# Cross-attention with a quantised FFN on one core: score matmuls issued by pairs of groups, with the lag, the engines' orders and the place of the weight preparation changed

## The edit

`WEIGHTS` goes from 8 to 12 and `LAG` from 4 to 5. TensorE takes two groups at a time: the bias matmuls of both, then the row and column matmuls of both. The column scores are now those of the batch before, with the groups of a pair exchanged. Before, they were three groups behind. The value product of a batch moves from the last group of the next step to the middle of the step after that, and the transposes of the weights go behind the last such product. The statistics and the reciprocal deviation of a pair of batches are taken one step earlier, into two buffers. ScalarE, VectorE and GpSimd get a new order within a step.

```diff
-        LEAD, LAG = 3, 4
+        LEAD, LAG = 3, 5
-        WEIGHTS = 8
+        WEIGHTS = 12
+        def turned_group(n):
+            return n + 1 - 2 * (n % 2)
 ...
 # TensorE
+                for half in range(2):
+                    rows = [NG * b + 2 * half + n for n in range(2)] if exists(j, p, NB) else []
+                    place = NG * (b - 1) + 2 * half
+                    places = [place, place + 1] if 1 <= b <= NB else []
+                    for s in places:
+                        c = turned_group(s)
+                        pe.wait_ge(maxed, c + 1)
+                        wait(pe, exped, s - 2)
+                        for t in range(NT):
+                            pe.matmul(col_scores[s % 3][:, t * S:(t + 1) * S],
+                                      neg_max[:, c % NG, t:t + 1].to_broadcast([P, P]),
+                                      ident_b[:, :], start=(t == 0), stop=False, skip_group_check=True)
+                    for n in range(2):
+                        if rows:
+                            wait(pe, maxed, rows[n] - 2)
 ...                        # 4 row matmuls of rows[n] by turns with 4 column matmuls of places[n]
+                    if half == 0 and exists(jo, po, NB):
 ...                        # value product of batch o = b - 2
+                    if half == 0 and is_batch(jo, po, NB - 1):
+                        turn_weights()
+                    if half == 1 and exists(jo, po, NB):
 ...                        # transposes of batch o
 # ScalarE, within step b
-                exponential(0); o_sb; k_parts; exponential(1); exponential(2); q_parts; exponential(3); y
+                exponential(0); exponential(1); q_parts; o_sb; k_parts; exponential(2); exponential(3); y
 # (exponential(n) is now that of place NG * (b - 1) + n)
 # VectorE, within step b
-                row_max(0); bn1; row_max(1); bn2; y_max; row_max(2); q_norm; row_max(3); weights; inv_sum; attn
+                row_max(0); row_max(1); inv_sum; attn; bn2; y_max; q_norm; row_max(2); bn1; row_max(3); weights
 # GpSimd, within step b
-                v_pad; rstd1; rstd2; k_parts; q_parts; h fill; x1
+                k_parts; q_parts; h fill; v_pad; x1; rstd2; rstd1 of the next pair
```

More of the change, by code:

```diff
@@ L97, in xattn_ffn_kernel @@
         ve1 = sb("ve1", [P, 2], F32)
-        rstd1 = sb("rstd1", [P, 2], F32)
+        rstd1 = sb("rstd1", [P, 2, 2], F32)
         bn2 = sb("bn2", [P, 2, 6], F32)
@@ L262, in wait_stack @@
                 eng.wait_ge(stacked[n % STACKS], 16 * (n // STACKS + 1))
-        LEAD, LAG = 3, 4
+        LEAD, LAG = 3, 5
         FILL = 8
-        WEIGHTS = 8
+        WEIGHTS = 12
         AHEAD = 2
-        WARM = {-2: (8, 0, 0, 0), -1: (12, 0, 0, 0), 0: (0, 2, 2, 3), 1: (2, 2, 1, 1)}
+        WARM = {-2: (8, 0), -1: (12, 0), 0: (0, 4), 1: (4, 2)}
         SCALE_WARM, QUANT_WARM, SPREAD_WARM = 16, 4, 18
@@ L372, in _, with rstd_of @@
             pool.wait_ge(w_filled, 1)
+            def rstd_of(m):
+                if m < NB // 2:
+                    pool.wait_ge(stats1, m + 1)
+                    pool.tensor_scalar(ve1[:, :], bn1[:, m % 2, 2:6:3], 1.0 / D, EPS, ALU.mult,
+                                       ALU.add).then_inc(var1, 1)
+                    pool.wait_ge(var1, m + 1)
+                    wait(pool, q_normed, 2 * (m - 1))
+                    pool.tensor_tensor(rstd1[:, m % 2, :], ve1[:, :], minus_half[:, :], ALU.pow).then_inc(rstd1_done, 1)
@@ L374, in step @@
             def step(j, p):
                 b = number(j, p)
[L377 to L386, removed]
@@ L388, in step @@
                 ja, pa = later(j, p, LEAD)
                 a = number(ja, pa)
[L390 to L408, removed]
@@ L426, in step @@
                     pool.wait_ge(h_filled, b - FILL + 1)
-                jr, pr = later(j, p, -2)
+                jv, pv = later(j, p, -1)
+                v = number(jv, pv)
+                if exists(jv, pv, NB):
+                    wait_load(pool, ctx_here, jv)
+                    wait(pool, pv_done, v - 1)
+                    vp = v_pad[:, pv].rearrange("k (u s) w -> k u s w", s=2)
+                    for s in range(2):
+                        pool.tensor_tensor(
+                            vp[:, :, s, s * DK:(s + 1) * DK],
+                            ctx_sb[:, v, :].rearrange("k (u s d) -> k u s d", s=2, d=DK)[:, :, s, :],
+                            ones_tile[:, 0:D // 2].rearrange("k (u d) -> k u d", d=DK), ALU.mult).then_inc(v_padded, 1)
+                jr, pr = later(j, p, -3)
                 r = number(jr, pr)
@@ L432, in step @@
                     pool.tensor_tensor(x1[:, r, :], x_sb[:, r, :], attn[:, pr, :], ALU.add).then_inc(x1_done, 1)
+                jc, pc = later(j, p, -5)
+                if pc == 0 and exists(jc, pc, NB):
+                    pool.wait_ge(stats2, jc + 1)
+                    pool.tensor_scalar(ve2[:, :], bn2[:, jc % 2, 2:6:3], 1.0 / D, EPS, ALU.mult,
+                                       ALU.add).then_inc(var2, 1)
+                    wait(pool, rstd2_done, 2 * jc)
+                    pool.tensor_scalar(neg_mean2[:, :], bn2[:, jc % 2, 1:5:3], -1.0, 0.0, ALU.mult,
+                                       ALU.add).then_inc(var2, 1)
+                    pool.wait_ge(var2, 2 * jc + 2)
+                    wait(pool, y_done, 2 * jc)
+                    pool.tensor_tensor(rstd2[:, :], ve2[:, :], minus_half[:, :], ALU.pow).then_inc(rstd2_done, 1)
+                    pool.wait_ge(rstd2_done, 2 * jc + 1)
+                    pool.tensor_tensor(shift2[:, :], neg_mean2[:, :], rstd2[:, :], ALU.mult).then_inc(rstd2_done, 1)
+                if pa == 1:
+                    rstd_of(ja + 1)
+            rstd_of(0)
             for_batches(pool, step)
@@ L472, in step, with exponential @@
                 n1 = number(j1, p1)
[L474 to L481, removed]
+                def exponential(n):
+                    s = NG * (b - 1) + n
+                    c = turned_group(s)
+                    if 1 <= b <= NB:
+                        act.wait_ge(col_scored, s + 1)
+                        wait(act, pv_done, c // NG - 1)
+                        act.activation(probs[:, c // NG % 2, c % NG, :], col_scores[s % 3], ACT.Exp,
                                        scale=SCALE).then_inc(exped, 1)
@@ L485, in step, with coarse_k @@
                 o = number(jo, po)
[L486 to L491, removed]
+                def coarse_k():
                     wait_load(act, ctx_here, ja)
@@ L497, in step @@
                         ACT.Copy).then_inc(k_hi, 1)
+                if b < 0 and exists(ja, pa, NB):
+                    coarse_k()
+                exponential(0)
                 exponential(1)
-                exponential(2)
                 if exists(ja, pa, NB):
@@ L506, in step @@
                         ACT.Copy).then_inc(q_hi, 1)
[L507 to L515, removed]
+                if exists(jo, po, NB):
+                    act.wait_ge(pv_done, o + 1)
+                    wait(act, r_turned, o)
+                    act.activation(o_sb[:, :, :].rearrange("r n q -> r (n q)"), o_ps[po], ACT.Copy).then_inc(o_copied, 1)
+                if is_batch(j, p, NB + 1):
                     act.wait_ge(w_turned, 1)
@@ L523, in step @@
                     act.activation(dn_row[:, :], d_row, ACT.Copy).then_inc(w_ready, 1)
+                if b >= 0 and exists(ja, pa, NB):
+                    coarse_k()
+                exponential(2)
+                exponential(3)
+                je, pe_ = later(j, p, -5)
+                e = number(je, pe_)
+                if exists(je, pe_, NB):
+                    act.wait_ge(rstd2_done, 2 * je + 2)
+                    act.activation(y[:, e, :], x1[:, e, :], ACT.Identity, scale=rstd2[:, pe_:pe_ + 1],
+                                   bias=shift2[:, pe_:pe_ + 1]).then_inc(y_done, 1)
                 if is_batch(j, p, WEIGHTS + 2):
@@ L602, in step @@
                 o = number(jo, po)
[L603 to L615, removed]
+                for half in range(2):
+                    if b in WARM:
+                        warm(WARM[b][half], psum[:, 7, :])
+                    rows = [NG * b + 2 * half + n for n in range(2)] if exists(j, p, NB) else []
+                    place = NG * (b - 1) + 2 * half
+                    places = [place, place + 1] if 1 <= b <= NB else []
+                    for s in places:
+                        c = turned_group(s)
+                        pe.wait_ge(maxed, c + 1)
+                        wait(pe, exped, s - 2)
@@ L616, in step @@
                         for t in range(NT):
-                            pe.matmul(bank[:, t * S:(t + 1) * S], neg_max[:, gs, t:t + 1].to_broadcast([P, P]),
+                            pe.matmul(col_scores[s % 3][:, t * S:(t + 1) * S],
+                                      neg_max[:, c % NG, t:t + 1].to_broadcast([P, P]),
```

(91 more changed lines are left out.)

## The program it belongs to

```python
x = x + xattn(layernorm(x), ctx, ctx)      # softmax(q k^T / sqrt(8)) v, 16 heads; k = v = ctx
x = x + ffn(layernorm(x))                  # below
# ffn: xq = fake_quant(x); h = silu(xq @ Wg.T) * (xq @ Wu.T); h = fake_quant(h); h @ Wd.T
# fake_quant of an activation: scale = sigmoid(clip) * max(|all of x|) / 127
# the weights are fake-quantised too, with one scale per row
```

## Baseline

| what | value |
|---|---|
| time, median of 2 runs | 215.06 us (214.73 to 215.4) |
| profiled execution | 214.7 us, span 212.9 us, mean granted clock 0.942 |
| busy in the span | PE 179.8 us (84%), VectorE 174.7 (82%), ScalarE 147.4 (69%), GpSimd 138.1 (65%) |
| the 128 row maxima | first starts at 9.8 us, last at 151.1 us |
| busy from 100 to 120 us | PE 18.74, VectorE 19.20, ScalarE 14.74, GpSimd 15.51 us |
| granted clock, stretches of 20 us | 1.00 to 40 us, 0.79 from 40 to 60, 0.95 from 60 to 80, then 1.00 |
| means from 100 to 134 us on VectorE | row maximum 681 ns, `q_norm` 512, `attn` 292, `inv_sum` 244; once in two batches: both `bn` 425 and 422, `y_max` 403 |

### Profiler output for the unedited kernel

The page is one execution under the profiler, slowest core; times in us unless marked ns, Lnnn a source line. Parts: engine busy times, 40 slices in busy tenths (PEclk is TensorE's granted clock), DMA queues, the critical chain, the costliest instruction groups (busy, mean ns, idle before and its releaser), DMA issues.

```text
span 212.9 us, 7513 instructions
## 1 busy us (share of the span) xinstructions
PE 179.8 (84%) x2884; PEld 119.6 (56%) x2886; DVE 174.7 (82%) x348; ACT 147.4 (69%) x311; POOL 138.1 (65%) x300
## 2 busy tenths in 40 slices
PE   4999999992999988889999899999977965684970
PEld 1357776761677655557676676677753523132860
DVE  3378898865869999999999889898733599996894
ACT  3347796791568666778677778787856999925950
POOL 7764787882678968888786797864312466520882
PEclk9999999998569999999999999999999999998575
DMA  4354467974223543443646443321000000000265
GB/s 148 79 137 108 102 116 118 128 126 100 49 48 82 77 100 63 96 100 76 107 92 83 102 96 58 74 55 28 5 0 0 3 0 0 0 0 3 63 183 150
DMA packets 48979, 15.71 MB, mean 74 GB/s; under 512 B 35824, under 2 KB 48944, under 8 KB 48944
## 3 DMA queue, kind: packets, MB, share of 16 engines
q1 hardware_dynamic: 48944, 15.23, 35.6%
HBM read 4.74 MB, written 2.10 MB: 32 GB/s over the span
## 4 chain that ended last, share of the span: by engine, by line
PE 27%; POOL 24%; DVE 19%; issue 15%; ACT 9%; DMA 1%; SPq 1%; POOLq 0%; another core or an unknown queue 0%; ACTq 0%; DVEq 0%
DVE neg_max L820 6%; PE psum L627 5%; PE psum L618 5%; PE psum L674 5%; PE psum L655 5%; POOL v_pad L383 4%; ACT ctx_sb L549 4%; PE psum L740 4%; POOL x L432 4%; POOL rstd L395 3%; DVE q_norm L848 3%; POOL q_parts L418 3%; POOL rstd L406 3%; POOL k_parts L412 2%; DVE gu_round L778 2%
## 5 line engine op out<-in xcount | busy, mean ns | idle before, releaser
L820 DVE TENSOR_REDUCE neg_max<-psum 128x4 bf16<-128x512 f32 x128 | 85.2, 683 | 6.9 <-PE psum L627 6.8
L481 ACT ACTIVATE probs<-psum 128x512 f32<-128x512 f32 x128 | 72.7, 595 | 7.5 <-PE psum L632 7.3
L618 PE MATMUL psum<-ident_b,neg_max 128*128 128x128 bf16 x512 | 51.4, 224 | 6.2 <-DVE neg_max L820 4.9
L632 PE MATMUL psum<-q_stack,k_stack 32*128 32x128 f16 x512 | 51.2, 220 | 0.0
L627 PE MATMUL psum<-k_stack,q_stack 32*128 32x128 f16 x512 | 51.2, 220 | 0.0
L618 PEld LDWEIGHTS psum<-ident_b,neg_max 128*128 128x128 bf16 x512 | 32.0, 99 | 22.5 <-DVE neg_max L820 9.6
L503 ACT ACTIVATE q_parts<-q_norm 128x256 f16<-128x256 f32 x32 | 13.3, 416 | 36.3 <-DVE q_norm L848 36.2
L627 PEld LDWEIGHTS psum<-k_stack,q_stack 32*128 32x128 f16 x512 | 28.8, 94 | 14.7 <-issue 2.1
L655 PE MATMUL psum<-probs,v_pad 128*32 128x128 f32 x1024 | 36.3, 285 | 0.0
L418 POOL TENSOR_TENSOR q_parts<-q_norm,q_parts 128x256 f16<-128x256 f32 x32 | 21.6, 674 | 11.9 <-ACT q_parts L503 11.9
L655 PEld LDWEIGHTS psum<-probs,v_pad 128*32 128x32 f32 x1024 | 27.1, 113 | 3.8 <-issue 0.6
(11 more groups left out here) (85 smaller groups left out, 256.9 us busy)
## 6 DMA issues: line engine op xcount, KB each, us to landing
x_sb<-in_x_dram SPq DMA_DIRECT2D x16, 128.0 KB, 2.4
ctx_sb<-in_ctx_dram SPq DMA_DIRECT2D x16, 128.0 KB, 2.5
out_dram<-x SPq DMA_DIRECT2D x8, 256.0 KB, 2.3
k_stack<-k_parts SPq DMA_TRANSPOSE x32, 2.6
q_stack<-q_parts SPq DMA_TRANSPOSE x32, 2.5
w_dn<-in_L_ffn_w_down_dram SPq DMA_DIRECT2D x1, 176.0 KB, 4.6
w_gu<-in_L_ffn_w_gate_dram SPq DMA_DIRECT2D x1, 128.0 KB, 3.1
w_gu<-in_L_ffn_w_up_dram SPq DMA_DIRECT2D x1, 128.0 KB, 2.7
```

Source lines behind the costliest of these rows:

```text
L481: act.activation(probs[:, pb, (g + 1) % NG, :], col_scores[cb % 3], ACT.Exp, scale=SCALE).then_inc(exped, 1)
L618: pe.matmul(bank[:, t * S:(t + 1) * S], neg_max[:, gs, t:t + 1].to_broadcast([P, P]), ident_b[:, :], start=(t == 0), stop=False, skip_grou ...
L632: return pe.matmul(bank[:, t * S:(t + 1) * S], k_stack[rows_of, number(js, ps) % STACKS, t, :], q_stack[rows_of, number(js, ps) % STACKS, ...
L820: dve.tensor_reduce(neg_max[:, g, :], row_scores[(NG * b + g) % 3].rearrange("q (t k) -> q t k", t=NT), AX.X, ALU.max, negate=True).then_i ...
```

## Timing with the edit

Run time went up by 15.0%.

| | before | after |
|---|---|---|
| time, median | 215.30 us (10 runs) | 248.94 us (11 runs, 246.26 to 252.06) |
| ratio to before | | 1.150, 95% interval 1.145 to 1.155 |
| profiled execution, span | 214.7 us, 212.9 us | 252.06 us, 250.2 us |
| busy: PE, VectorE | 179.8, 174.7 us | 193.7, 169.6 us |
| mean granted clock | 0.942 | 0.834 |

The change makes the kernel 15% slower. The profiled execution after the change is the slowest of its 11 runs, 3 us above the median; in the other executions the mean granted clock was 0.849 to 0.882. VectorE works no longer than before, but it waits. These are two rows of the page before, then the same two of the page after: busy us, mean ns, then the idle time ahead and what ended it.

The account below looks back on a forecast made before the run. The attention pipeline was taken as VectorE-bound before, and after the change as paced by a loop over four engines at about 4.85 us per batch. Sum: 215 + 20 - 8 - 7 = 220 us, range 206 to 227.

Parts of the forecast that it names:

- The loop over four engines: Attention pipeline: q_norm, ScalarE's copies, exponential(2), bias matmuls, row maxima, next q_norm; 4.85 us per batch against 4.1, +20 us.
- The weights' stall: At batch 8 VectorE waits 4.0 us for the weights' load; by batch 12 it has landed, so the wait goes.
- the clock behind it: PE idles during the weights' load, then its clock falls to 0.79 and 0.95 over 40 to 80 us; estimated 4 us.
- Weight preparation in VectorE's idle time: About 7 us of weight preparation, until now in VectorE's full order, falls into its new idle time.
- The two savings without a price: Paired bias matmuls save TensorE two matmul shape changes per batch; the wait for the reciprocal deviation goes; neither sized.
- The chances: Whole kernel: 0.30 faster by over 2%, 0.22 within 2%, 0.48 slower.
- The other side: ScalarE's loop piece overlaps more, VectorE's 3.9 us per batch stays the limit, stall and clock loss gone: 205 us.

## Afterwards

### Why the prediction was wrong

**The cause.** The changed kernel took 248.94 us where the one before took 215.30, because new program orders on GpSimd and ScalarE close dependency loops that are longer than VectorE's work for a batch. The longest runs once in two batches. It starts with `q_norm` on VectorE, goes on with ScalarE's copies `q_parts`, `o_sb` and `k_parts`, and then with GpSimd's whole step up to `rstd2` and `shift` (the deviation and the shift of the second normalisation), which the change put near its end. ScalarE's `y` waits for `shift`, and behind `y` in program order stand two exponentials, three copies and exponential(2), the third of a step's four, which release the bias matmuls, the row scores, the maxima and the next `q_norm`. It measures 12.42 us for two batches in the pair followed, 12.20 us on average over 22 batches, and ScalarE waits 37.8 us in all for `shift`. The same 22 batches took 102.66 us before and 134.15 us after. With the block of `rstd2` and `shift` alone moved to the head of GpSimd's step the kernel took 232.36 us, half of the loss, and the wait for `shift` fell to 2.6 us. With `v_pad`, GpSimd's copy of the values, ahead as well, and `o_sb` and exponential(2) ahead of the other copies on ScalarE, it took 205.2 us. Every other part of the change was still in it, so the paired matmuls, the longer lag and the late weights are not what costs time. That the orders cost the time is shown. How the last 27 us divide between the loop over ScalarE's copies and the one over `v_pad` and the value product was not tried one by one.

**The loop over four engines, 4.85 us per batch.** The prediction found that exponential(2), behind three copies on ScalarE that wait for `q_norm`, gates the next step's row scores and so the next `q_norm`, and made the time slower for that reason. The loop is real: with the block of `rstd2` and `shift` moved it measured 4.77 us per batch at full clock. But it was not the longest. This is the step that failed: "A batch then takes about 4.85 us where it took 4.1, over some 27 batches, so +20 us". It followed one path through ScalarE's step and left out `y`, the step's last instruction, and what that waits for. The changed kernel needed 6.1 us per batch on average, 6.2 in the pair followed. The terms that it summed, the copies, the exponential, the matmuls and VectorE's part, came out within 0.1 us per batch; the missing term was GpSimd's step, 4.49 us of every 12.42.

**The weights' stall, 4 us, and the clock behind it, 4 us.** The prediction took 8 us off, as the later weight preparation would no longer wait for its load. With `WEIGHTS = 12` alone the kernel before went from 215.55 to 210.85 us. The stall was right, the 4 us for the clock were not: without the stall the clock fell to 0.91 from 60 to 100 us instead, and the time gained was 4.7 us.

**Weight preparation in VectorE's idle time, -7 us.** No run shows it. With the block of `rstd2` and `shift` moved, the stretch with the weight preparation ran at 5.4 us per batch (10 batches in 53.67 us from 72.78 us on), against 4.77 in an undisturbed pair of batches, and the lower clock and the loop over `v_pad` lie in the same stretch, so what the preparation costs there is not separated.

**The two savings without a price.** VectorE's wait for the reciprocal deviation ahead of `q_norm` was said to go. It was 6.6 us before and is 4.6 us after, of which 0.3 us lie between 40 and 180 us. That the paired bias matmuls save changes of matmul shape was not tried alone.

**The chances.** Slower had 0.48, and it came; the range of 206 to 227 us did not hold it. The other side, 205 us with VectorE's own work as the limit, was worked out for the case that the loop does not bind, and that kernel exists: with the orders mended it took 205.2 us, with VectorE busy 39.6 of 40 us. That the numbers agree so closely is in part luck, as it needed 4.2 us per batch there and not 3.9.

**The clock.** The mean granted clock fell from 0.942 to 0.834 in the profiled executions, and the value product of 32 matmuls took 1.94 us in stretches at 1.2 GHz instead of 1.08 at 2.4 GHz. It looks like a cause, but with filler matmuls that held it at 1.00 the long loop still took 11.78 us for two batches instead of 12.20, and the kernel 255.45 us. Of the 31.5 us that the change costs over 22 batches that is 4.5 us. The clock came back when the orders alone were changed: 0.926 with the block of `rstd2` and `shift` moved, 0.966 with all of them mended. So its fall follows from the waiting and explains only a small part of the time.

### What to carry to other kernels

In a software pipeline over engines with one program order each, write down for each instruction that waits both its releaser and its neighbour ahead on the same engine, and follow all closed paths back to the same instruction one or two batches later; the longest, divided by its batches, sets the pace. A path can pass through two loops by turns: with the block of `rstd2` and `shift` moved, the two loops that were followed measured 4.77 and 4.67 us per batch, and the kernel still needed 5.4 us. Look above all at work that occurs only once in two batches and at the last instruction of a step: an unimportant one that waits there, such as `y`, holds up all that stands behind it. Put an instruction with no one waiting on it behind those that close a loop, and test a new order only after every loop through the moved instruction has been followed, since moving one exponential forward by three places cost another 41 us here.

### What the runs showed of the hardware

TensorE's granted clock had little weight even when it fell to half for stretches, since less than 1.4 of the loop's 12.42 us lay on TensorE: this part took 1.31 us at 1.2 GHz and 0.91 us at 2.4 GHz. The 32 small matmuls of a value product took 1.08 us at 2.4 GHz and 1.94 us at 1.2 GHz, and the row-score matmuls of 128 columns started 0.05 to 0.06 us apart at the one level and 0.10 to 0.11 us at the other, each together with a column-score matmul on other rows of the array. The Trainium skill, TensorE: Matmul & The Clock Gate, in "Wait — 56ns, not 53.3ns?", gives 55.6 and 106.7 ns from start to start of back-to-back matmuls of 128 columns; the trace agrees. On GpSimd the raising of two elements per partition to a power is shown with 0.70 us, a subtraction of 256 elements per partition with 0.67 us, so a "tiny" reciprocal deviation is a full-sized term of a loop.
